# Eight even slots per tile on every engine of a recurrent gated layer with a routed FFN, Wo as whole fp32, buffer clearing and expert setup spread over early tiles

### What does this kernel compute?

```python
def step(carry, xs):                       # lax.scan over S=128 steps, batch 32, D=256
    r, state = carry
    qt, kt, vt = xs                        # q = layernorm(x), k = v = ctx
    r = decay * r + kt * vt
    inp = (qt * r).reshape(B, D) @ Wi.T + bi
    gate = sigmoid(inp @ Wg.T + bg)
    blended = gate * state + (1.0 - gate) * inp
    state = tanh(blended @ A.T + inp @ Bm.T)
    return (r, state), state @ Wo.T + bo
x = x + tanh(g_xattn) * scanned
fx = layernorm(x)
shared_out = swiglu(fx @ w_shared_in) @ w_shared_out
probs = softmax(fx @ w_gate + gate_bias);  top-2 of E=8 experts -> wdense
hid = swiglu(fx @ w1_shared)
routed_out = sum over e of wdense[:, e] * (hid @ w2[e])
x = x + tanh(g_ffn) * (shared_out + routed_out)
```

### Which lines change?

Every engine's `iteration` is rewritten so that each of the eight slots between steps holds a similar amount of side work, with each operation in a slot behind the one that makes its input. TensorE's order per iteration becomes: slot 0 first half of w1, slot 1 Wo and second half of w1, slot 2 inp, slot 3 shared out and gate, slot 4 bm and the transposes of x1, slot 5 nothing (duos or pairs in the late tiles), slot 6 A and first half of sh, slot 7 second half of sh, logits and the transposes of x, now a tile earlier. Wo is one fp32 weight used with the fp32 state, so the state's split into halves on ScalarE and GpSimd is gone. The zeros are written to `hrows` by SyncE in three pieces for each buffer in iterations 1 to 6, no longer by ScalarE in the setup. The maxima of w2 go from tile 0 to iteration 1 and its split from iteration 1 (ScalarE) to iterations 3 to 6. TensorE's filler matmuls (`kept_warm`) are gone. Duos, scatters and gathers get other places: 26 of 36 duos lie before iteration 16, against 24.

```diff
-            def kept_warm(n):
-
-                for _ in range(n):
-                    pe.matmul(bank[5][:, 0:P], ident[:, :], ident[:, :], start=True, stop=True)
...
-        for n, at in enumerate([(i, slot) for i in (8, 9, 10, 12, 13) for slot in (0, 2, 4, 5)]
-                               + [(i, slot) for i in (14, 15) for slot in (0, 2)]
-                               + [(16, slot) for slot in range(6) for _ in range(2)]):
+        AT = ([(i, slot) for i in (8, 9, 10, 12) for slot in (0, 2, 4, 5)] + [(13, slot) for slot in (0, 1, 2, 4, 5)]
+              + [(14, slot) for slot in (0, 1, 2)] + [(15, 1), (15, 5)] + [(16, slot) for slot in range(5) for _ in range(2)])
...
+            def cleared(n, piece):        # SyncE, in iterations 1 to 6
+
+                if n == 0 and piece == 0:
+                    sp.wait_ge(zeros_ready, 1)
+                at = slice(PIECES[piece], PIECES[piece + 1])
+                sp.dma_start(hrows[n].rearrange("(b p) d -> p b d", p=P)[:, at, :],
+                             zeros[:, :].unsqueeze(1).to_broadcast([P, at.stop - at.start, 2 * D])).then_inc(zeroed[n], 16)
...
-            act.wait_ge(zeros_ready, 1)   # ScalarE, setup
-            for n in range(2):
-                act.dma_start(hrows[n].rearrange("(b p) d -> p b d", p=P),
-                              zeros[:, :].unsqueeze(1).to_broadcast([P, MOST_BLOCKS, 2 * D])).then_inc(zeroed, 16)
             bias_set(1, first)
             ret_high(1, first)
...
                 recurrence(i, 1, k)       # TensorE
                 if k.has(c):
                     pe.wait_ge(wo_bias, k.n(c))
-                    pe.wait_ge(st_hi, k.n(c))
-                    pe.wait_ge(st_lo, k.n(c))
+                    pe.wait_ge(st_ready, k.steps(c, STEPS))
                     for s in range(HALVES):
-                        last = token_product(bank[B_WO][:, s * D:(s + 1) * D],
-                                             lambda part, kc: split["wo"][part][:, kc, :], st_s[c % 2], s, False)
+                        for kc in range(KC):
+                            last = pe.matmul(bank[B_WO][:, s * D:(s + 1) * D], state[c % 2][:, kc, s * P:(s + 1) * P],
+                                             whole_wo[:, kc, :], start=False, stop=(kc == KC - 1), skip_group_check=True)
                     last.then_inc(wo_done, 1)
+                if k.has(d):
+                    pe.wait_ge(hs_ready, k.n(d))
+                    w1_part(d, D, bank[B_W1B], w1_done, k)
...
+                recurrence(i, 2, k)
+                inp_product(a, k)
...
                 recurrence(i, 3, k)
-                if not ahead:
-                    inp_product(a, k)
-                    gate_product(a, k)
+                ...                       # the shared out product, from slot 2
+                gate_product(a, k)
...
+                recurrence(i, 4, k)
+                addend_bm(a, k)
+                ...
+                x1_transposed(c, k)
...
                 recurrence(i, 6, k)
+                addend_a(a, k)
                 if k.has(c):
                     pe.wait_ge(xn2_hi, k.n(c))
                     pe.wait_ge(xn2_lo, k.n(c))
-                    feature_product(bank[B_SHA], "sh", xn2_s[c % 2], True)
+                    feature_product(bank[B_SHA], "sh", xn2_s[c % 2], True).then_inc(sha_done, 1)
...
-            gated_state(0, 5, first)      # VectorE, tile 0; the maxima now lie in iteration 1
-            retained(2, first)
-            for e in range(3):
-                expert_max(e)
...
-                if ahead:                 # ScalarE; now w2_high(2 * (i - 3)) and the next one in iterations 3 to 6
-                    w2_high(0)
-                    w2_high(1)
```

More of the change, by code:

```diff
@@ L665, in inp_product @@
                     return
[L666 to L671, removed]
+                if a == 1:
+                    pe.wait_ge(inp_ready, k.n(0))
                 pe.wait_ge(ret_hi, k.n(a))
@@ L775, in _, with w1_part @@
             recurrence(0, 7, first)
[L776 to L785, removed]
+            def w1_part(d, col, dst, done, k):
+                if k.dense(d):
+                    feature_product(dst, "w1", xn2_s[d % 2], True, col=col).then_inc(done, 1)
                     return
@@ L798, in duos_at @@
                         pe.wait_ge(st_ready, STEPS * TILES)
-                        if n >= duos_before(len(CHUNKS) - 1) + 2:
+                        if AT[n - 2][0] >= TILES:
                             pe.wait_ge(y_ready, n - 1)
                     elif slot == 0:
-                        pe.wait_ge(inp_ready, i + 1)
-                        if first.dense(i - 3):
-                            pe.wait_ge(pair_used[2], first.nth(i - 3))
+                        if (i - 1, 5) in DUOS:
+                            pe.wait_ge(y_ready, evacuated(i - 1, 5))
+                    elif slot == 1:
+                        pe.wait_ge(lg_ready, i - 1)
@@ L822, in iteration @@
+                duos_at(i, 0)
+                if i == 2:
                     pe.wait_ge(wmax_ready, 6 + E)
                     pe.wait_ge(scale_chain, 9)
[L824 to L834, removed]
@@ L942, in iteration @@
                             pe.wait_ge(routing, 7 * (q + 1))
-                    if k.has(a):
-                        pe.wait_ge(ret_ready, k.n(a))
+                    if k.has(d):
+                        pe.wait_ge(hid_ready, k.n(d))
+                    else:
+                        pe.wait_ge(ret_ready, k.n(1))
                     if k.dense(d):
@@ L1165, in y_evacuated_at @@
                 if i < TILES:
-                    slots = {1: (0,), 3: (2,), 5: (4,), 6: (5,)}.get(spot, ())
+                    slots = {1: (0,), 2: (1,), 3: (2,), 6: (4, 5)}.get(spot, ())
                 else:
@@ L1173, in iteration @@
                 a, c, d, f = i + 1, i - 1, i - 2, i + 2
-                ahead = k.static and i == 1
-                if k.has(c):
-                    if k.has(c - 1):
-                        act.wait_ge(wo_done, k.n(c - 1))
-                    act.wait_ge(st_ready, k.steps(c, STEPS))
-                    act.copy(flat(st_s[c % 2][0][:, :, :]), flat(state[c % 2][:, :, :])).then_inc(st_hi, 1)
-                tanh_step(i, 0, k)
-                if ahead:
-                    inp_biased(a, k)
+                tanh_step(i, 0, k)
@@ L1184, in iteration @@
+                wo_preset(c, k)
+                if i == 1:
+                    act.wait_ge(load["wgate"], 16)
+                    act.wait_ge(scale_chain, 7)
+                    act.mul(flat(raw_wgate[:, :, :]), flat(raw_wgate[:, :, :]), scale[:, WGATE:WGATE + 1]).then_inc(scaled, 1)
+                    act.wait_ge(scaled, 2)
+                    act.copy(wgate_s[:, :, 0:E], raw_wgate[:, :, :]).then_inc(wide_hi, 1)
+                tanh_step(i, 1, k)
+                ret_high(a, k)
                 if k.has(d):
@@ L1537, in _ @@
             last.then_inc(setup_dve, 1)
+            dve.memset(ones8[:, :], 1.0)
+            dve.memset(zeros[:, :], 0.0).then_inc(zeros_ready, 1)
             weight_max("Wo", WO, 16)
@@ new lines, in weighed @@
+            def weighed(d, k):
+                if not k.has(d):
+                    return
+                dve.wait_ge(esum_ready, k.n(d))
+                dve.reciprocal(rsum[:, :], esum[:, :]).then_inc(rsum_ready, 1)
+                dve.wait_ge(rsum_ready, k.n(d))
+                dve.tensor_scalar(rsg[:, :], rsum[:, :], tgf_un[:, 0:1], None, ALU.mult).then_inc(rsg_ready, 1)
+                dve.wait_ge(rsg_ready, k.n(d))
+                if k.dense(d):
+                    dve.wait_ge(picked_ready, k.nth(d))
+                    dve.tensor_tensor(wts[d % 2][:, :, :], picked[:, :, :],
+                                      rsg[:, :].unsqueeze(2).to_broadcast([P, HALVES, E]), ALU.mult).then_inc(wts_ready, 1)
+                    dve.wait_ge(wts_ready, k.nth(d))
+                else:
+                    dve.tensor_tensor(mix[:, d, :, :], ex[:, :, 0:2], rsg[:, :].unsqueeze(2).to_broadcast([P, HALVES, 2]),
+                                      ALU.mult).then_inc(mix_ready, 1)
@@ L1587, in iteration @@
             def iteration(i, k):
                 a, c, d, e, f = i + 1, i - 1, i - 2, i - 3, i + 2
-                ahead = k.static and i == 1
-                sparse = k.static and i <= 2
-                early = k.static and i == 2
                 gated_state(i, 0, k)
+                retained(a, k)
+                if k.has(d):
+                    dve.wait_ge(lg_done, k.n(d))
+                    product = bank[B_LG][:, 0:HALVES * 2 * E].rearrange("p (s v e) -> p s v e", s=HALVES, v=2)
+                    dve.scalar_tensor_tensor(out=lg_b[:, :, :], in0=product[:, :, 0, :], scalar=in_un[:, 2:3],
+                                             in1=gb_all[:, :].unsqueeze(1).to_broadcast([P, HALVES, E]),
+                                             op0=ALU.mult, op1=ALU.add).then_inc(lg_b_ready, 1)
```

(99 more changed lines are left out.)

513 lines of the change are left out of this document (179 added, 334 removed).

### Where does the old version spend its time?

One profiled execution on the slowest core, in us unless ns is written; L12 is line 12 of the kernel. 1 busy time (PEld: TensorE's weight loads), 2 busy tenths in 40 slices (PEclk: granted clock), 3 DMA queues, 4 the chain that ended last, 5 costly groups with the idle time before them and its releaser, 6 DMA issues.

```text
span 544.8 us, 12372 instructions
## 1 busy us (share of the span) xinstructions
PE 437.6 (80%) x4402; PEld 361.4 (66%) x4402; DVE 380.4 (70%) x1304; ACT 226.8 (42%) x536; POOL 213.0 (39%) x241
## 2 busy tenths in 40 slices
PE   5947578789898878699998878897988989939760
PEld 4945467678776667588897867786876757716420
DVE  3639957977778776768787685858873868503884
ACT  3535577354455444345555453544442213212100
POOL 4001353422222645522235555554555162450622
PEclk8979889999899989999999999999999989968895
DMA  7998002021120313175554236873823027983334
GB/s 154 251 378 251 1 0 60 1 60 30 32 59 2 98 41 97 56 139 103 133 114 117 93 93 99 173 151 97 162 98 102 34 76 138 236 162 104 106 99 144
DMA packets 102508, 59.16 MB, mean 109 GB/s; under 512 B 74288, under 2 KB 92720, under 8 KB 102448
## 3 DMA queue, kind: packets, MB, share of 16 engines
q1 hardware_dynamic: 91792, 39.74, 32.0%
q0 software_dynamic: 4736, 12.59, 7.9%
q10 hardware_dynamic: 5920, 6.03, 3.1%
HBM read 23.74 MB, written 25.56 MB: 90 GB/s over the span
## 4 chain that ended last, share of the span: by engine, by line
PE 41%; DVE 27%; issue 13%; ACT 9%; another core or an unknown queue 4%; DMA 3%; POOL 2%; SPq 1%; DVEq 0%; POOLq 0%; ACTq 0%
PE bank L554 15%; PE bank L565 9%; DVE ret_lo L1275 3%; DVE u_hi L1315 3%; PE rec L702 3%; PE rec L612 3%; PE rec L584 3%; PE rec L579 2%; DVE u_full L1317 2%; PE bank L612 2%; ACT c L994 2%; ACT state L983 2%; DVE x L1461 2%; DVE u_lo L1320 2%
## 5 line engine op out<-in xcount | busy, mean ns | idle before, releaser
L1315 DVE SCALAR_TENSOR_TENSOR u_hi<-gt,state 128x64 f16<-128x64 f32 x127 | 38.2, 301 | 93.9 <-ACT state L983 86.0
L983 ACT ACTIVATE state<-rec 128x64 f32<-128x64 f32 x128 | 36.4, 285 | 139.8 <-PE rec L584 101.6
L1874 POOL DMA_INDIRECT yg<-yrows,slots_i x48 | 49.6, 1034 | 43.4 <-DVE WgT L1353 20.8
L579 PE MATMUL rec<-u_hi,a_hi 128*128 128x32 f16 x512 | 48.4, 196 | 14.6 <-DVE u_hi L1315 13.8
L1861 POOL DMA_INDIRECT hrows<-hid_rows,slots_i x48 | 51.9, 1082 | 16.2 <-issue 13.9
L579 PEld LDWEIGHTS rec<-u_hi,a_hi 128*128 128x128 f16 x512 | 36.9, 99 | 26.0 <-DVE u_hi L1315 23.1
L1820 POOL TENSOR_TENSOR rs<-ve,minus_half 128x2 f32<-128x2 f32 x16 | 12.5, 784 | 91.7 <-DVE nm L1486 91.7
L579 PE MATMUL rec<-u_hi,a_lo 128*128 128x32 f16 x512 | 47.9, 195 | 0.0
L554 PE MATMUL bank<-xn_hi,sh_hi 128*128 128x256 f16 x128 | 35.9, 281 | 12.0 <-DVE xn_lo L1743 12.0
L554 PE MATMUL bank<-ret_hi,inp_hi 128*128 128x256 f32 x64 | 20.9, 326 | 24.4 <-DVE ret_lo L1275 24.4
L584 PE MATMUL rec<-u_lo,a_hi 128*128 128x32 f16 x512 | 36.8, 195 | 4.0 <-DVE u_lo L1320 2.7
(11 more groups left out here) (300 smaller groups left out, 1533.9 us busy)
## 6 DMA issues: line engine op xcount, KB each, us to landing
hrows<-zeros ACTq DMA_DIRECT2D x2, 2944.0 KB, 23.0
yrows<-squares_sh SPq DMA_DIRECT2D x18, 256.0 KB
x_sb<-in_x_dram SPq DMA_DIRECT2D x16, 256.0 KB
c_sb<-in_ctx_dram SPq DMA_DIRECT2D x64, 64.0 KB
xr_sb<-in_x_dram SPq DMA_DIRECT2D x16, 256.0 KB
yrows<-squares_w SPq DMA_DIRECT2D x15, 256.0 KB
raw_w<-in_L_ffn_w_dram SPq DMA_DIRECT2D x8, 256.0 KB, 8.5
out_dram<-raw_w SPq DMA_DIRECT2D x8, 256.0 KB
```

Source lines behind the costliest of these rows:

```text
L579: pe.matmul(o[:, oc, :], w[:, kc, oc * P:(oc + 1) * P], u_hi[t % 2][:, kc, :], start=False, stop=False, skip_group_check=True)
L983: act.activation(step_of(state[i % 2], t), step_of(rec[i % 2], t), ACT.Tanh, scale=1.0 / PSCALE).then_inc(st_ready, 1)
L1315: dve.scalar_tensor_tensor(out=u_hi[p][:, :, :], in0=gate, scalar=1.0, in1=old, op0=ALU.add, op1=ALU.mult).then_inc(uh_ready, 1)
L1874: pool.indirect_dma_start(yg[t % 4][:, s, pick, :], None, yrows[q % 2], bass.IndirectOffsetOnAxis(ap=slots_i[q][:, at:at + 1], axis=0), bo ...
```

### How long did it take before?

| | |
|---|---|
| time, median of 3 runs | 551.27 us (548.12 to 553.1) |
| the profiled execution's own time | 546.49 us, span 544.8 us |
| mean granted TensorE clock | 0.934 of full speed |
| TensorE matmul busy | 437.6 us (80% of the span) |
| VectorE busy | 380.4 us (70%) |
| ScalarE busy | 226.8 us (42%) |
| GpSimd busy | 213.0 us (39%) |
| TensorE busy by stretch | 21.7 of 34 us (0 to 34), 42.1 of 57 (34 to 91), 84.9 of 102 (91 to 193), 57.9 of 89 (456 to 545) |
| tanh of the state, first and last start | 33.7 and 456.1 us |

### What was expected?

The prediction took TensorE to bound the steady tiles, at some 24 to 27 us a tile. Gains of 6.5 (setup), 4 (tile 0), 8 (steady tiles) and 5 (tail) summed to 23.5 us, giving 528 us, between 511 and 544.

### What happened to the run time?

Change in run time: +2.5%.

The kernel became slower: 565.08 us (559.78 to 569.19, 10 runs) against 550.84 us (547.28 to 557.08, 10 runs) for the kernel before. The ratio is 1.025 (95% interval 1.0203 to 1.0298). Some executions fall into a slower state (one of the ten runs of the kernel after did), and all ratios here are taken from fast runs alone. The profiled execution took 562.37 us, with a span of 560.6 us. The page of the kernel after: its head, its busy times, and the chain by engine.

A forecast was written before the change was run, and what follows sets the result against it.

The forecast's parts named there:

- the term of the steady tiles: Steady tiles, bounded by TensorE: 22 us of waits removed, less 8 us for Wo and 6 us for new waits, 8 us gained.
- The setup: Before the first tanh: clearing zeros on SyncE instead of ScalarE removes a wait on the chain, 6.5 us gained.
- Tile 0 without the w2 maxima: Tile 0: w2's maxima leave the chain and the rest of that setup moves to later tiles, 4 us gained.
- The tail: Behind the last tanh: two duos fewer, where TensorE also waits for rows to come back transposed, 5 us gained.
- two waits of TensorE: Steady tiles: waits for low halves of retained input (17.2 us) and normalised rows (12.0 us) mostly go, 22 us gained.
- Wo as fp32: Steady tiles on TensorE: eight fp32 passes cost more than twelve f16 matmuls, 0.5 us a tile, 8 us lost in all.
- tighter hand-overs: Steady tiles: new waits, such as the second layernorm passing through four engines within two slots, may take 6 us.
- The rival that was named: Steady tiles: two or three hand-overs miss their 3 us slot, 50 us lost over 14 tiles, about 558 us; slower given 0.07.

### Why was the prediction wrong?

The prediction was 528 us, between 511 and 544, with 0.86 for faster. The kernel took 565.1 us against 550.8 (ratio 1.025, 1.0203 to 1.0298).

**The main cause.** The change moved GpSimd's indirect DMAs (the scatters and gathers of routed rows) from groups of mostly one to four, with other operations between, into unbroken trains of 6 to 10 at the end of an iteration. While such a train is issued, the sums of the recurrence reach ScalarE's tanh late, up to 7.9 us, and the recurrence is a chain: what one step waits, the tile waits. Three runs show it. The new kernel with its scatters and gathers back in short groups took 534.1 us (ratio 0.9658 to the kernel before, 0.9617 to 0.9699), so the trains cost some 31 us and the rest of the change is a gain. The old kernel with nothing but the long trains took 573.1 us (ratio 1.0367, 1.0273 to 1.0462). And the new kernel with the trains where they are, but a power of 0.74 us on GpSimd behind every second DMA, took 537.3 us. The tanh's wait that the profile could not name was 33.6 us before, 75.4 us after, 33.4 us with short groups, 78.7 us in the old kernel with trains, and 2.5 us with the pauses. And the longer the train, the later the sum: over all traces at most 1.9 us late under trains of two, and up to 8.6 us under trains of ten.

**The step that failed** is the term of the steady tiles (8 us gained, measured 40.5 us lost), by a cost that the prediction put at nothing. It went through the setup, tile 0, the steady tiles and the tail, and gave the new places of the scatters and gathers no term at all, as if they were off-path work of an engine that was busy 213 us of 545. GpSimd's own busy time even fell, to 182.6 us. What costs is not how long GpSimd works but what its trains do to TensorE's results. The trace of before held the warning: 33.6 us of waits of the tanh with no known releaser, in eleven pieces of up to 7.2 us.

**The setup (predicted -6.5 us, from taking the 9.32 us issue of zeros off ScalarE): right, 1.3 us short.** The first tanh started at 33.7 us before and starts at 28.5 us now, -5.2 us.

**Tile 0 without the w2 maxima (predicted -4 us): right in size.** Tile 0 went from 24.9 to 20.6 us, -4.3; no run moves the maxima alone. Tiles 1 and 2, which had no term, gained too (29.8 to 23.4 and 24.8 to 22.7 us); the first three tiles together gave 12.8 us.

**The tail (predicted -5 us, from two duos fewer behind the last tanh): right in size by luck**, -6.6 us. The same two duos lie earlier in the new kernel with short groups, and there the stretch behind the last tanh is 88.6 us (span 532.8 less 444.2 us up to that tanh), as long as the 88.6 us before. The old kernel with the long trains has 85.1 us there. So the gain went with the places of the scatters and gathers; how was not isolated.

**The steady tiles (predicted -8 us: two waits of TensorE shrink by 22 us, against 8 us for Wo as fp32 and 6 us for tighter hand-overs): wrong in sign even without the trains.** They measured +40.5 us, from 342.9 to 383.4 us for tiles 3 to 15. With short groups it is 350.0 us, still +7.1; with only a quarter of the scatters and gathers, 326.9 us in the new order against 321.2 us in the old, +5.7. The reading that two waits a tile would go was right: the waits for the low halves of the retained input (17.2 us in all) and of the normalised rows (12.0 us) are no longer listed in this stretch. Wo cost what was forecast: at full clock its product took 1.97 us a tile instead of 1.48, some 8 us over 16 tiles. But the tiles did not become shorter.

At least a part of what ate the gain is the empty slot 5. There TensorE has only the thin matmuls of the recurrence and two idle pieces of 1.27 us (tile 3 of the new kernel, 108 to 112 us). The granted clock then stands at its lower level, 0.5, from 112.1 to 115.5 us, and the product with A behind the slot took 3.68 us, where it took 1.97 us in the timeline of the old kernel. Six filler matmuls in that slot of tiles 1 to 7, in the kernel with short groups, brought the granted clock of a stretch of 58 us from 0.92 to 1.00, the product to 1.99 us and tiles 3 to 5 from 75.7 to 70.0 us; the kernel went from 534.1 to 526.8 us, with intervals that overlap slightly (0.9617 to 0.9699 and 0.9521 to 0.9643). With a quarter of the scatters and gathers, where late sums hardly play a part (4.1 us in all), the same product took 3.3 to 3.8 us in each of tiles 3 to 7, together 8.3 us more than in the old order: more than the 5.7 us that this order lost there. Even so tiles 3 to 15 with short groups and fillers took 343.7 us, level with the 342.9 us of before, and not 8 us less; what holds the last of it was not isolated.

**The rival that was named** (hand-overs that do not fit a 3-us slot, 558 us) comes near the measured time for the wrong reason. (Its own terms, 50 us lost against 45 gained, give about 556 us.) With only a quarter of the scatters and gathers left in both kernels the new order took 498.5 us and the old 513.1 (0.9024 and 0.931 of the same kernel before), so hand-overs did not make it slower as a whole.

**The trains cost in two ways.** The late sums (those that released the tanh over 0.6 us behind their modelled end, added up) grew by 20.4 us (36.1 to 56.5 us), half of the 40.5 us that the steady tiles lost. The time at half clock within the recurrence grew from 32.7 to 64.9 us as well, and the short groups alone brought it back to 34.1 us and the late sums to 30.2 us. So nearly all of that growth goes with the trains, where TensorE idles behind late sums; how much of the 40.5 us each of the two makes up was not separated.

**What stays open** is what holds TensorE's result back. Of the 99 late sums in the eight traces, 96 overlap a train of GpSimd's indirect DMAs, and the other three are under 1 us; in the kernels before and after the remaining sums were released within 0.02 us of their modelled end on average. But that end is modelled in the trace, so whether the matmul ran late or its signal came late is not settled. One stretch speaks for the matmuls: in tile 7 the release of the sum came 5.35 us behind its modelled end (204.76 us), and that of the product of inp, next in TensorE's order, 5.39 us behind its own (206.26 us); the two stayed 1.5 us apart, as if TensorE had stood still, and did not come together as held signals would. The product ahead of the sum (the second half of w1) was released at 205.84 us, 1.43 us late and in the midst of the train, so some signal of TensorE did get through. Other transfers did not hold it up there: of the 388 packets that the DMA queues started from 200.4 to 215.4 us, 384 were those of the scatters, and none brought instructions. Which resource is shared was not tested. That a pause of 0.74 us after every second indirect DMA ends most of it shows that the length of the unbroken train matters; the pauses also lower the rate, from two in 2.56 us to two in some 3.3 us, and this was not tried by itself. Why it matters they do not show.

### What carries over to other kernels?

An engine with spare time is not free to use in any pattern: indirect DMAs issued by GpSimd in one train delayed the results of another engine's short dependent steps, and the same number of them with a small operation after every second one hardly did (late sums of 56.5 us in all against 7.3). Where a recurrence crosses two engines each step, look in the trace for waits with no known releaser before moving DMA issues, and give their places a term of their own in the sum. A slot that is emptied on TensorE can slow the one behind it: compare the same product's time before and after (here 1.97 and 3.68 us), and the granted clock of the stretch.

### What did the runs show of the hardware that was not expected?

An indirect DMA of 128 rows kept GpSimd for 0.97 us, and in a train one followed the other each 1.28 us. The page "Perfetto Trace Analysis" of the Trainium skill (section "DMA Instruction — SWDGE (GPSIMD)") says that the end the profiler shows for such an instruction is when its descriptors have been generated, not when the data has moved. The trace agrees: the last of the eight scatters in tile 7 ended on GpSimd at 210.03 us, and the last 48 of their 384 packets were started from 210.6 to 211.1 us.

Under a train, the sums of TensorE came up to 7.9 us late in the kernel after and up to 8.6 us in the old kernel with long trains. In the kernel with short groups the latest came 4.8 us late, in tile 14, under the one train of 10 scatters that it still has there (400.93 to 413.79 us; the tanh behind it starts at 413.89 us). The page "SBUF — State Buffer" of the Trainium skill (section "Who interferes with whom") says that only the port pair that VectorE and GpSimd share causes contention, and that DMA never contends with a compute engine. No run here shows which port or other resource is at work, but the runs show a cost on other engines: with the same data moved, 565.1 us in trains and 537.3 us with pauses.

ScalarE's own issue of the transfer of zeros to `hrows` held it for 9.32 us before; issued by SyncE in three pieces for each buffer, it left ScalarE with no idle piece over 2.70 us from 10 to 32 us.
